# Attention with the sequence outermost, retrieval with 32 stationary columns, and one-hots of b stored by pairs of tokens

**Profiler page.** How to read it: one execution, slowest core, us unless ns; L and a number is a source line. 1 busy time by engine, 2 the same in 40 slices (tenths; PEclk the granted TensorE clock), 3 DMA queues, 4 the chain that set the end, 5 groups by cost and what they waited for, 6 DMA issues and landing times. The chain is left out here.

```text
span 2257.9 us, 42613 instructions
## 1 busy us (share of the span) xinstructions
PE 1976.8 (88%) x15672; PEld 1607.6 (71%) x15672; DVE 1470.2 (65%) x3367; ACT 812.2 (36%) x1366; POOL 490.3 (22%) x457
## 2 busy tenths in 40 slices
PE   7899999999998868999974666669599999999996
PEld 5788888888886656778741222246489999999996
DVE  0045555555555546544448999945899898989974
ACT  4422322232323324444445544423243333333330
POOL 2233333333334019100003666520000000000000
PEclk9999999999999969999986988879799999999998
DMA  1100000000002033222210000030102111111101
GB/s 60 34 13 11 21 21 10 21 10 21 21 10 74 0 119 101 86 86 96 86 33 0 0 1 1 0 121 0 76 39 77 39 74 42 53 63 40 76 39 38
DMA packets 47705, 96.81 MB, mean 43 GB/s; under 512 B 10944, under 2 KB 28224, under 8 KB 44872
## 3 DMA queue, kind: packets, MB, share of 16 engines
q1 hardware_dynamic: 47484, 95.13, 12.6%
q10 hardware_dynamic: 108, 0.15, 0.0%
HBM read 92.75 MB, written 2.51 MB: 42 GB/s over the span
## 5 line engine op out<-in xcount | busy, mean ns | idle before, releaser
L1674 PEld LDWEIGHTS re_ps_wheel<-re_sb_spread,re_sb_of_b 128*128 128x128 bf16 x3072 | 216.4, 155 | 7.4 <-issue 2.1
L1674 PE MATMUL re_ps_wheel<-re_sb_spread,re_sb_of_b 128*128 128x32 bf16 x3072 | 217.2, 255 | 0.4 <-DVE re_sb_spread L1855 0.4
L1741 ACT ACTIVATE re_sb_z<-re_ps_misc 128x512 bf16<-128x512 f32 x192 | 105.8, 593 | 243.3 <-PE re_ps_misc L1621 188.2
L1664 PE MATMUL re_ps_wheel<-re_sb_z,re_sb_is_b 128*128 128x32 bf16 x3072 | 178.6, 235 | 9.9 <-DVE re_sb_is_b L1817 9.8
L1664 PEld LDWEIGHTS re_ps_wheel<-re_sb_z,re_sb_is_b 128*128 128x128 bf16 x3072 | 176.7, 115 | 10.6 <-issue 10.6
L1298 POOL TENSOR_TENSOR sc_sb_bx<-sc_sb_dtx,sc_sb_bs 128x1024 f32<-128x1024 f32 x64 | 150.5, 2353 | 84.4 <-DVE sc_sb_h L1310 70.4
L1310 DVE TENSOR_TENSOR_SCAN sc_sb_h<-sc_ps_a,sc_sb_bx 128x512 f32<-128x512 f32 x128 | 150.3, 1206 | 21.1 <-ACT sc_ps_a L1288 21.1
L1014 DVE TENSOR_TENSOR mo_sb_gated<-mo_sb_hidden,mo_sb_gate 128x512 f32<-128x512 f32 x100 | 72.8, 728 | 130.0 <-ACT mo_sb_hidden L984 129.4
L413 DVE COPY at_sb_v<-at_ps_v 128x256 f32<-128x256 f32 x128 | 53.6, 419 | 158.7 <-PE at_ps_v L296 158.7
L491 POOL TENSOR_TENSOR g_sb_squares_sum<-g_sb_squares_sum,at_sb_qT 128x512 f32<-128x512 f32 x64 | 81.7, 1277 | 346.2 <-ACT at_sb_qT L396 346.2
L294 PE MATMUL at_ps_v<-at_sb_wH,all_sb_x_part 128*128 128x256 f32 x512 | 131.1, 334 | 8.9 <-POOL at_sb_w_part L470 8.9
(11 more groups left out here) (249 smaller groups left out, 4875.1 us busy)
## 6 DMA issues: line engine op xcount, KB each, us to landing
re_sb_b_all<-re_b SPq DMA_DIRECT2D x16, 2048.0 KB, 7.4
mo_sb_gate<-mo_gates SPq DMA_DIRECT2D x36, 256.0 KB, 3.1
at_sb_w<-in_qkv_w_dram SPq DMA_DIRECT2D x17, 384.0 KB, 3.1
mo_sb_w<-in_w_dram SPq DMA_DIRECT2D x10, 640.0 KB, 9.6
mo_sb_gate<-mo_gates SPq DMA_DIRECT2D x20, 192.0 KB, 2.8
mo_sb_gate<-mo_gates SPq DMA_DIRECT2D x16, 224.0 KB, 3.0
at_sb_tbl<-in_decay_dram SPq DMA_DIRECT2D x17, 193.5 KB, 2.9
mo_sb_gate<-mo_gates SPq DMA_DIRECT2D x20, 160.0 KB, 2.6
```

The lines of the kernel that those rows point to most:

```text
L1664: last = nc.tensor.matmul(wheels[:, q, :, t].rearrange("p (a r) -> p a r", a=2), is_b[:, token, :], z[:, n, :, :].rearrange("p r (a t) -> ...
L1674: last = nc.tensor.matmul(wheels[:, q, :, t], of_b[T % 2][q // 2][:, :, (q % 2) * QT + t], spread[:, q, n, :, t], start=(n == 0), stop=(n ...
L1741: nc.scalar.activation(z[:, n, 4 * j:4 * j + 4, :].rearrange("p a t -> p (a t)"), misc[j % 2][:, :], ACT.Copy).then_inc(S["z_ready"], 1)
```

**Starting point.**

- median of the runs: 2260.09 us (2259.31 to 2260.62)
- the profiled execution's own time: 2259.77 us
- its span, first to last instruction: 2257.9 us
- PE busy: 1976.8 us, 15,672 matmuls
- PEld busy: 1607.6 us
- DVE busy: 1470.2 us
- ACT busy: 812.2 us
- POOL busy: 490.3 us
- mean granted clock of PE: 0.945 of full speed

**Computes.**

```
qkv = silu(x @ qkv_w.T); q, k, v = split(qkv)          # 32 heads of 64, sequences of 512
per block: aw = (q @ k.T) * decay
           y  = aw @ v + (q * q_decay) @ state
           state = state * block_decay + (k * k_decay).T @ v
out = (sigmoid(x @ gate_w.T) * rmsnorm(y)) @ out_w.T
...
h = silu(x @ W_up.T + b_up) @ W_down.T + b_down          # 128 wide
sim = q(h) . keys                                        # 8 heads, 2 halves, 45 keys
per head: top 8 of each half, top 8 of the 64 sums -> 64 experts per token
z = silu(h . down_embed[indices] * softmax(scores))
out = sum over the 64 of z * up_embed[indices]           # 2048 experts
```

**Change tried.**

**Attention.** The unit becomes k = 2·sequence + pair: the sequence is outside, the pair inside. v is projected for both pairs at once, in the even units alone: 24 matmuls of 256 moving columns for two units (`wvH`, `wvL`), all three products summed in PSUM. ACT applies silu on the way out of PSUM (`keep_v`); DVE's `sum_v` is gone. The weights come in three loads (`load`, `load_v`, `load_tables`) with semaphores of their own; POOL cuts all of them in the last two units of a turn. Those of the first turn are loaded by SP ahead of the gate weights (`load_first`, called in `gate_phase`) and cut by POOL behind its gate loop (`cut_first`); for this the gate phase now runs inside attention's scope. SP waits at the end of attention for the last tables. The tables in DRAM are padded by two pairs in place of one. The projection's semaphores are now allocated, cleared and freed (`sem_cleared`, with a barrier of all engines at the end of that phase).

**Retrieval.** Gather and scatter swap their operands: 32 columns of `z` or of `spread` are stationary and the 128 one-hot columns move; four pairs of tokens stand in the four groups of 32 columns of PE, and their results on four groups of 32 partitions. So the result of the gather is turned: ACT copies it to SBUF (`pull`, 4 copies), and 32 fp32 matmuls of 64 columns with a constant `twin` (`select`) sum out the rows that belong to each token and turn them back. `weigh` becomes two products over all partitions. The scatter's result is copied by ACT (`lift`, 4) and transposed by PE (`flip`, 16) before `copy_W`. The first part of `product` moves ahead of `select`; the two halves of the scatter stand together, with the scores behind them. `of_b` is laid out as [16 pairs, 128, 2 tokens] in place of [128, 32 tokens], and `rows` shrinks with it; `of_a` has half the elements; `spread` is set to zero once at the start and then written in its two blocks alone. `found` is one product over 1024 elements in place of two over 512 with a strided output, and its reduction becomes three additions (`four`, `two`, `xy`). `copy_turned` makes two copies in place of three.

In PE's order, one turn of retrieval's loop, before: L1664 is the gather, L1674 the scatter, L1621 and L1628 z, L1637 the scores, L1647 and L1652 turned slots and weights, L1683 `product`.

The diff, cut to its core:

```
-def gate_phase(nc, M, D, G):
+def gate_phase(nc, M, D, G, load_first, cut_first):
...
                 sp.sem_inc(w_low, HALVES)
+                load_first(sp)
...
+        def v_done(i, b, half):
+            return done(i, 2 * b + half)
+        def v_of(b, j):
+            return v[:, 1 if j == 0 else 2 * (b % 2), :, :]
...
+                for j in range(HALVES):
+                    sp.wait_ge(t_loaded[j], (TURNS + 1) * 32)
+            def project_v(pe, i, b, half):
+                pe.wait_ge(v_ready, v_done(i, b, half) - 1)
                 for t in range(2):
                     start = b * BLK + (2 * half + t) * P
+                    to = ps_v[:, 2 * t * P:2 * (t + 1) * P]
                     for c in range(KD):
+                        nc.tensor.matmul(to, M.xH[:, c, start:start + P], wvH[:, c, :], start=(c == 0), stop=False)
+                        nc.tensor.matmul(to, M.xH[:, c, start:start + P], wvL[:, c, :], start=False, stop=False)
+                        last = nc.tensor.matmul(to, M.xL[:, c, start:start + P], wvH[:, c, :], start=False,
+                                                stop=(c == KD - 1))
...
+                def keep_v(i, b, half):
+                    act.wait_ge(v_product, v_done(i, b, half) - UNITS)
+                    act.wait_ge(attended, done(i, HALVES * (b - 1)))
+                    for j in range(HALVES):
+                        last = nc.scalar.activation(v_of(b, j)[:, 2 * half:2 * half + 2, :],
+                                                    ps_v[:, :].rearrange("p (t a f) -> p a t f", t=2, a=HALVES)[:, j],
+                                                    ACT.Silu)
...
-                        if k + 1 < UNITS:
-                            sum_v(i, k + 1)
...
+                        if k == UNITS - 2:
+                            cut(pool, 0, i + 1)
+                            cut_v(pool, i + 1)
+                        if k == UNITS - 1:
+                            cut(pool, 1, i + 1)
...
+                    for j in range(q * JQ, (q + 1) * JQ):
                         for n in range(PARTS):
-                            last = nc.tensor.matmul(wheels[:, q, :, t].rearrange("p (a r) -> p a r", a=2),
-                                                    is_b[:, token, :],
-                                                    z[:, n, :, :].rearrange("p r (a t) -> p a r t", a=2)[:, :, :, token],
-                                                    start=(n == 0), stop=(n == PARTS - 1))
+                            for g in range(QUARTERS):
+                                token = QUARTERS * j + g
+                                last = nc.tensor.matmul(
+                                    wheel[g * 2 * ROWS:(g + 1) * 2 * ROWS, j * P:(j + 1) * P],
+                                    z[:, n, :, :, token].rearrange("p a r -> p (a r)"),
+                                    is_b[:, token, :], start=(n == 0), stop=(n == PARTS - 1))
...
+                def select(T, c):
+                    after(pe, "pull", T * QUARTERS + 2 * c + 2)
+                    for k in range(2 * JQ):
+                        j = c * 2 * JQ + k
+                        for half in range(2):
+                            of = slice(half * TWIN, (half + 1) * TWIN)
+                            last = nc.tensor.matmul(wheel[of, c * BLK + k * TWIN:c * BLK + (k + 1) * TWIN],
+                                                    pulled[:, j, of], twin[:, half, :], start=True, stop=True)
...
-                            last = nc.tensor.matmul(wheels[:, q, :, t], of_b[T % 2][q // 2][:, :, (q % 2) * QT + t],
-                                                    spread[:, q, n, :, t], start=(n == 0), stop=(n == PARTS - 1))
+                            for g in range(QUARTERS):
+                                token = QUARTERS * j + g
+                                last = nc.tensor.matmul(
+                                    wheel[g * 2 * ROWS:(g + 1) * 2 * ROWS, j * P:(j + 1) * P],
+                                    spread[:, n, :, token],
+                                    of_b[T % 2][token // HALF_TWIN][:, token % HALF_TWIN // 2, :, token % 2],
+                                    start=(n == 0), stop=(n == PARTS - 1))
...
+                def flip(T, q):
+                    after(pe, "lift", T * QUARTERS + q + 1)
+                    for j in range(q * JQ, (q + 1) * JQ):
+                        last = nc.tensor.transpose(wheel[:, j * P:(j + 1) * P], lifted[:, j, :], M.ident[:, :])
...
-                    nc.vector.tensor_tensor(of_b[T % 2][c][:, :, :], rows[:, :, :],
-                                            splitT[T % 2][:, 0, c * HALF_TWIN:(c + 1) * HALF_TWIN].unsqueeze(1)
-                                            .broadcast_to([P, GRID, HALF_TWIN]), ALU.is_equal
+                    shape = [P, HALF_TWIN // 2, GRID, 2]
+                    t = slice(c * HALF_TWIN, (c + 1) * HALF_TWIN)
+                    nc.vector.tensor_tensor(of_b[T % 2][c][:, :, :, :], rows[:, :, :].unsqueeze(1).broadcast_to(shape),
+                                            splitT[T % 2][:, 0, t].rearrange("p (t k) -> p t k", k=2).unsqueeze(2)
+                                            .broadcast_to(shape), ALU.is_equal
...
+                    then(nc.vector.tensor_tensor(found[:, :, :, :].rearrange("p a i (h k) -> p (a i) h k", h=RHEADS),
+                                                 hit[:, :, :, :].rearrange("p a i (h k) -> p (a i) h k", h=RHEADS),
+                                                 place16[:, :, :, :].rearrange("p a i h -> p (a i) h").unsqueeze(3)
+                                                 .broadcast_to([P, 2 * K_HEAD, RHEADS, K_HEAD]), ALU.mult))
                     now()
-                    then(nc.vector.tensor_reduce(xy[:, :, :], found[:, :, :, :], AX.X, ALU.add))
+                    then(nc.vector.tensor_tensor(four[:, :, :, :], found[:, :, 0:4, :], found[:, :, 4:8, :], ALU.add))
+                    now()
+                    then(nc.vector.tensor_tensor(two[:, :, :, :], four[:, :, 0:2, :], four[:, :, 2:4, :], ALU.add))
+                    now()
+                    then(nc.vector.tensor_tensor(xy[:, :, :], two[:, :, 0, :], two[:, :, 1, :], ALU.add))
...
+                then(nc.vector.memset(spread[:, :, :, :], 0.0))
```

335 lines of the change are left out of this document (187 added, 148 removed).

**Effect.** The kernel now needs 7.3% less time.

The changed kernel takes 2095.5 us, the median of four runs (2092.5 to 2097.7), against 2259.7 before: a ratio of 0.927 (95% interval 0.926 to 0.929). The profiled execution took 2096.1 us with a span of 2094.3, 163.6 less than before.

| stretch | before | after | difference | forecast |
|---|---|---|---|---|
| start to the first gate matmul | 14.59 | 18.92 | +4.3 | +4 |
| from there to attention's first matmul | 100.47 | 91.44 | −9.0 | −9 |
| attention, to the end of its last state passes | 563.6 | 527.2 | −36.4 | −33 |
| from there to the first product of the projection | 10.1 | 14.0 | +3.9 | +3 |
| from there to the first fill of z in retrieval | 909.2 | 910.1 | +0.9 | +1 |

A forecast was written before the change was run, and what follows sets the result against it. PE bounded retrieval and attention, DVE close behind in retrieval; after the change DVE would end last there. 2259.8 − 122 (tiles) − 3 (ends) − 33 (attention) − 1 (seams) = 2100.8 us, predicted 2101; eight-in-ten range 2055 to 2190.

The forecast's parts named there:

- DVE's tile: DVE's busy time per retrieval tile: from 35.2 to 27.9 us, ending last, 2.9 above PE.
- PE's tile: PE's time per retrieval tile: from 38.4 to 25.0 us, with `select` 2.1 and `flip` 2.7 added.
- the choice of 3.0 us for gather and scatter: Retrieval on PE: four column groups overlap with the loss seen for two, 3.0 us each; range 2.6 to 6.3.
- The tile: Retrieval's whole tile: DVE's 27.9 plus 2.5 of waits and steps, 30.4 us; 15 intervals × 8.2 give −122 us.
- The ends of retrieval: Front: two `look_up`s save 4.2 each, memset puts back 3.5; end: `lift` and `flip` add 2; sum −3 us.
- Attention: Attention stage: v in 256-column matmuls saves 18 us, shorter state passes 15; −33 us (−24 to −38).
- The seams: Gate stage to attention, attention to projection: −7, −2, +4, about +3 and +1; sum −1 us (−8 to +4).
- (d): Rival: in retrieval the four column groups run one after the other, 68 ns a matmul; slower, 2324 us; chance 0.08.
- (a): Rival: groups overlap partly; 33 ns a matmul gives 2140 us, the 25 ns rule 2125; chance 0.16 together with (c).
- (b): Rival: one-hots of b lose DVE's pace of two, +5.3 us per tile, 2180 us; chance 0.14, alone or with (a).
- (c): Rival: idle stretches drop PE's clock to 1.2 GHz, gather to `select` end 4 to 7 us later; 2140; 0.16 with (a).
- (e): Rival: retrieval's chain is shorter, `found` at 0.6 and no waits, 28.2 us per tile, 2068 or 2055; chance 0.09.

The follow-up runs named there:

- run 4: The changed kernel with `found` as before: two products with a strided output and one reduction; 2156.6 us.
- run 3: The changed kernel with two bf16 parts in place of three in gather and scatter, 128 matmuls in place of 192 in each; 2070.6 us.
- run 7: The changed kernel with the one-hots of b stored token by token (32 x 128) in place of in pairs (16 x 128 x 2); 2132.2 us.
- run 11: The changed kernel with two unused DVE reductions per half of v where `sum_v` stood, in 24 of attention's 64 units; 2097.3 us.
- run 1: The changed kernel with gather's and scatter's matmuls ordered one column group after the other, in place of the four taking turns; 2190.2 us.
- run 9: The changed kernel with the first part of `product` in the middle of the gather, in place of behind its end; 2100.4 us.

**Why the prediction was right.**

2101 was forecast and 2095.5 measured, inside 2055 to 2190, and the mechanism was the one named: PE's small matmuls shrink until DVE ends last. But the closeness of the number is luck: two errors of some 14 us each cancel in it.

- **DVE's tile.** 27.9 forecast, 28.56 measured. `found` (1.2, measured 1.22), its additions (0.9, 1.0 with the other two), `of_a` (−0.6), `of_b` (4.49, 4.48) and `weigh`'s products (−2.5, −2.8) came out. Two steps I had left at their old cost rose: `weigh`'s reduction reads a strided view and takes 1.91 in place of 1.22, and `spread` 3.87 in place of 3.56. DVE's idle time in an undisturbed tile is 1.5, not 2.5, which more than makes up for it.
- **PE's tile.** 25.0 forecast, 27.6 measured. The step that failed is the choice of 3.0 us for gather and scatter, taken from `ps_out` in two groups. The fp32 pairs there are 61 ns apart and could not show a floor at 24. The mean is 23 to 24 ns, with 128 columns as with 64. The Trainium skill's rule ("TensorE: Matmul & The Clock Gate", Part 1: starts never closer than about 25 ns) was set against that row; it comes near in the mean, but not as it stands, as more than half of the recorded starts are less than 20 ns apart. `flip` was 0.8 us shorter than forecast, since 16 transposes in a row take 0.12 each where three took 0.17.
- **The tile.** 30.4 forecast; 30.03 undisturbed, 31.28 in the mean. The 1.25 us between them are 17.5 over the 14 tiles: 16.0 in the nine tiles in which PE stops (the stops themselves make 13.5 of it, short ones included), which no step of the forecast has, and 1.5 in the first and the last, which have none. Together with the start from 38.56 in one tile, where the mean before is 38.51, the 14 tiles gave 101 of 115.
- **The ends of retrieval.** −3 forecast beside 15 intervals. At the end the last scatter (13.5 to 4.6, shows two halves of one) lies on the path with nothing beside it, and I forgot this gain of PE's own: −6.8 for +2, and 1.5 in the last interval. At the front it is −9.8 for −5, and that is DVE's. The two `look_up`s gave 7.2 where 8.4 was forecast (29.28 to 22.08 us ahead of the first gather; run 4, with the old `found`, has 29.28 again). The 3.5 put back for the memset aren't there: it takes 2.62 us and lies ahead of the first fill of z. From the first gather to the first scatter it is 18.80 for 21.44, which I hadn't counted: the scatter waits for `spread`, a shorter gather does not move it (run 3), slower one-hots on DVE do (run 7, 23.0).

```profile
1602.59 5.20 PE L1761 MATMUL re_ps_wheel<-re_sb_of_b,re_sb_spread 128*32 128x128 bf16 x192 [2.26 <-DVE re_sb_spread L1966]
```

- **Attention.** −36.4 for −33. The state passes gave 56 × 0.19 = 10.6, where 15 were forecast: 0.27 came from the last unit of a turn, where PE also waits 0.55 us for `weights` ahead of them, so that they find the state steps done, and run 11 shows 0.1 us of slack. The rest, 25.8, was forecast at 18 and is v: summed over the distances of PE's starts, its matmuls took 122.6 us before and 96.6 after. For two units that is 3.83 before, where the one half read gave 3.44, and 3.02 after for 2.88.
- **The seams.** +0.1 in sum for −1, and each piece within 1 us of its forecast, the last of them by luck: of the +0.9 given to the barrier the memset is 1.1 and the barrier about 0.5 (PE waits 6.09 us behind the projection, 5.58 before), and stages that the change does not touch moved by −1.3 to +2.4. The trace of after and of before, at the start of the gate and the end of attention:

```profile
18.92 0.79 PE L195 MATMUL gt_ps_bank<-all_sb_x_part,gt_sb_wH 128*128 128x512 f32 x1 [18.92 <-POOL gt_sb_wL L171]
...
110.36 0.38 PE L361 MATMUL at_ps_v<-at_sb_wvH,all_sb_x_part 128*128 128x256 f32 x1 [2.10 <-DVE at_ps_state_sum L479]
...
636.65 0.94 PE L436 MATMUL at_ps_out<-at_sb_q_decayed,at_sb_state 128*128 128x128 f32 x6
...
651.61 0.80 PE L738 MATMUL pr_ps_bank<-pr_sb_GH,all_sb_xT_part 128*128 128x512 f32 x1 [2.72 <-DVE pr_sb_GL L773]
```

```profile
677.71 0.94 PE L366 MATMUL at_ps_out<-at_sb_q_decayed,at_sb_state 128*128 128x128 f32 x6
...
688.74 0.50 PE L685 MATMUL pr_ps_bank<-pr_sb_GH,all_sb_xT_part 128*128 128x512 f32 x1 [2.25 <-DVE pr_sb_GL L720]
```

- **The rivals.** (d) falls with run 1, and (a) at 33 ns with the spacing. (a) by the rule of 25 ns had PE better than the forecast (28.6, measured 27.6, against 25.0), and its tile of 32 is as near to the mean of 31.28 as my 30.4; its time of 2125 was 30 too long. (b) is what run 7 builds, and the changed kernel keeps the pace, as the pairs are meant to. (c): the granted clock is 1.00 in the two tiles above and 0.97 over retrieval, and the idle stretch ahead of the gather is 1.7 us, not 4. Run 4 has the long stretch: PE idles some 5.4 us ahead of each gather. The granted clock is then 0.50, the level of 1.2 GHz, while the gather runs (the one shown goes from 1798.86 to 1804.16) and 1.00 behind it, and that gather takes 5.3 us for 4.4. So (c) is real, but its price is 0.9 us on PE, not 4 to 7. (e): `found` took 1.22, not 0.6, and DVE still idles for 1.5.

```profile
1797.40:1804.20 6.80, 5.34 (x193) 5.19 (x193) 6.77 (x10) 1.85 (x3) 0.00 (x0) 0.50 0.43 149
```


**What stays open.** That the stops are late instructions is a reading, not shown: no row names a fetch. It fits that they lie multiples of 127.3 matmuls apart, that they come where matmuls follow each other at 23 to 30 ns (none in run 1, at 45 in gather and scatter), that fewer instructions lessen them (run 3), and that a slow stretch takes most of them out of the gather (run 9). The Trainium skill ("Runtime: NRT & Kernel Launch", Instruction fetch mechanics) has instructions come in blocks of 256, which is 128 loads with their matmuls, and calls the cost mostly hidden; the distance agrees, and if the reading is right, the hiding fails here by up to 1.6 us a time. Why the DMA of the b list touches the stops in `select` and not those in the gather wasn't tried.

**What to carry to other kernels.**

When a pass of small matmuls is turned over to column groups, price it from both sides: the engine that is left ends last, and the pass itself meets a floor per load and matmul (here a mean of 23 to 24 ns) that no row of longer matmuls shows. The layout has to suit both users at once, DVE that writes it in runs of two and PE that streams it with a small stride; either alone gave back 37 or 104 of the 164 us. Where a software pipeline is shortened, count its two ends by themselves, each by the engine that is on the path there: at the end of this one PE's own gain counts, which DVE hides in the middle; at its front DVE's.
